# A graph network kernel on one core: loads in order of use, padded edge rows, and edge work woven into the node projection

**Profile.** One profiled execution on the slowest core, in us unless ns is written; L12 is line 12 of the kernel. 1 busy time (PEld: TensorE's weight loads), 2 busy tenths in 40 slices (PEclk: granted clock), 3 DMA queues, 4 the chain that ended last, 5 costly groups with the idle time before them and its releaser, 6 DMA issues.

```text
span 159.4 us, 2701 instructions
## 1 busy us (share of the span) xinstructions
PE 148.3 (93%) x1013; PEld 138.4 (87%) x1013; DVE 136.3 (86%) x230; ACT 109.2 (68%) x183; POOL 5.1 (3%) x22
## 2 busy tenths in 40 slices
PE   6799999999979999979999979999999989979990
PEld 6699999998959999959999959999999979956780
DVE  6983997999979999988999978998869989844974
ACT  3057822987586698769598669498596998047860
POOL 6000000000000000000000000000000000000023
PEclk9999999999999999999999999999999999999997
DMA  4999999999999999986878990049910000000002
GB/s 94 334 430 413 286 420 425 428 421 425 418 421 427 413 425 379 351 316 215 282 247 319 335 372 9 2 99 216 251 31 0 2 4 0 0 0 4 0 0 99
DMA packets 5826, 37.13 MB, mean 233 GB/s; under 512 B 1044, under 2 KB 1622, under 8 KB 2390
## 3 DMA queue, kind: packets, MB, share of 16 engines
q1 hardware_dynamic: 5593, 36.77, 62.1%
q10 hardware_dynamic: 221, 0.20, 0.5%
HBM read 36.52 MB, written 0.39 MB: 232 GB/s over the span
## 4 chain that ended last, share of the span: by engine, by line
PE 73%; DVE 15%; ACT 5%; DMA 4%; issue 1%; SPq 0%; DVEq 0%
PE bank L359 15%; PE bank L356 15%; PE bank L365 15%; PE bank L403 6%; DMA shared<-ef 4%; DVE xhat L937 3%; PE bank L481 3%; DVE w_lo L982 2%; PE bank L386 2%; PE bank L586 2%; PE bank L582 2%; PE bank L590 2%; PE bank L392 2%; ACT w_hi L753 1%; DVE stats L927 1%
## 5 line engine op out<-in xcount | busy, mean ns | idle before, releaser
L982 DVE TENSOR_TENSOR w_lo<-ring,w_hi 128x1152 fp32r<-128x1152 f32 x52 | 68.8, 1351 | 1.9 <-ACT w_hi L753 1.8
L753 ACT CAST w_hi<-ring 128x1152 fp32r<-128x1152 f32 x52 | 58.7, 1158 | 7.8 <-PE bank L365 4.3
L356 PE MATMUL bank<-w_hi,aggT_hi 128*128 128x384 f32 x84 | 19.9, 344 | 0.0
L359 PE MATMUL bank<-w_lo,aggT_hi 128*128 128x384 f32 x84 | 19.4, 338 | 0.0
L365 PE MATMUL bank<-w_hi,aggT_lo 128*128 128x384 f32 x84 | 18.9, 340 | 0.0
L356 PE MATMUL bank<-w_hi,nodesT_hi 128*128 128x384 f32 x72 | 18.0, 358 | 0.0
L359 PE MATMUL bank<-w_lo,nodesT_hi 128*128 128x384 f32 x72 | 16.6, 337 | 0.0
L365 PE MATMUL bank<-w_hi,nodesT_lo 128*128 128x384 f32 x72 | 16.4, 335 | 0.0
L359 PEld LDWEIGHTS bank<-w_lo,aggT_hi 128*128 128x128 f32 x84 | 14.9, 188 | 0.4 <-DVE w_lo L982 0.4
L356 PEld LDWEIGHTS bank<-w_hi,aggT_hi 128*128 128x128 f32 x84 | 14.7, 188 | 0.5 <-ACT aggT_hi L719 0.5
L365 PEld LDWEIGHTS bank<-w_hi,aggT_lo 128*128 128x128 f32 x84 | 14.7, 188 | 0.1
(11 more groups left out here) (153 smaller groups left out, 221.4 us busy)
## 6 DMA issues: line engine op xcount, KB each, us to landing
ring<-wstream SPq DMA_DIRECT2D x26, 1152.0 KB, 10.4
ring<-wo SPq DMA_DIRECT2D x1, 2304.0 KB, 13.0
shared<-ef SPq DMA_DIRECT2D x4, 512.0 KB, 7.5
we_sb<-we SPq DMA_DIRECT2D x1, 768.0 KB, 5.9
x_sb<-x SPq DMA_DIRECT2D x1, 384.0 KB, 6.3
out<-ring SPq DMA_DIRECT2D x3, 128.0 KB, 1.7
small<-small_in ACTq DMA_DIRECT2D x1, 161.0 KB, 5.7
brow<-bias_p SPq DMA_DIRECT2D x6, 6.0 KB
```

Of the source, the lines that this page charges most:

```text
L356: pe.matmul(bank[:, 0:HF], his[i], w_hi[:, js, i, :], start=start and i == 0, stop=False)
L359: pe.matmul(bank[:, 0:HF], his[i], w_lo[:, js, i, :], start=False, stop=False)
L753: nc.scalar.copy(w_hi[:, j % JSLOTS, :, :], ring[:, g % SLOTS, part * JU:(part + 1) * JU, :]).then_inc(hi_ready, 1)
L982: V.tensor_tensor(w_lo[:, j % JSLOTS, :, :], ring[:, g % SLOTS, part * JU:(part + 1) * JU, :], w_hi[:, j % JSLOTS, :, :].bitcast(F32), ALU ...
```

**Timings so far.**

| what | before |
|---|---|
| median time (3 runs) | 160.7 us (160.66 to 160.79) |
| profiled execution, its time and span | 161.28 us, span 159.4 us |
| PE busy | 148.3 us (93%) |
| DVE, ACT, POOL busy | 136.3, 109.2, 5.1 us |
| chain that ended last | PE 73%, DVE 15%, ACT 5%, DMA 4% |
| DMA | 37.13 MB |
| `x_sb` load, 384 KB | 6.3 us from issue to landing |
| `ring` load, 1152 KB (median) | 10.4 us from issue to landing |

**Computes.**

```python
def L0(h, src, dst, ef):                     # 128 nodes, 2048 edges, D = 768, ef is 2048 x 256
    nodes = h @ Wn.T + bn
    edge_proj = ef @ We.T + be
    for l in range(3):
        msgs = nodes[src] + nodes[dst] + edge_proj
        agg = segment_sum(msgs, dst)
        t = concatenate([nodes, agg]) @ W1[l].T + b1[l]
        t = relu(layernorm(t) * ln_g[l] + ln_b[l])
        nodes = t @ W2[l].T + b2[l] + nodes
    ...                                      # 8 heads of attention over the nodes, Wqkv, Wo
def L1(h, src, dst):                         # 12 heads of 64, attention over the edges
    ...
h = relu(layernorm(x)); x = x + L0(h, src, dst, edge_attr_256)
h = relu(layernorm(x)); x = x + L1(h, src, dst)
```

**Patch.** The edge features come in 5 parts (2, 2, 4, 4, 4 tiles) in place of 4, and each partition's row of a part is followed by 48 unused words in memory. The small constants are loaded after the first two weight groups, by SyncE; the first weight group comes in two halves with a semaphore each. GpSimd splits the bias and issues the nine `brow` loads, where VectorE split and SyncE issued. VectorE makes one-hots by one broadcast instruction per part; the source one-hots come after the layer norm and `low(0)`. ScalarE converts the destination one-hots before the square root, and the first weights before the ReLUs. On TensorE edge tiles 8 to 11, the counts and tiles 12 to 15 stand between passes of the node projection; `turn_counts` comes after a further pass; warm-up matmuls are 34 and then 20 in place of 42.

```diff
...
 HC = C // 2
 HF = D // 2
 ET = E // 128
-EF_LOADS = (0, 4, 8, 12, ET)
+EF_LOADS = (0, 2, 4, 8, 12, ET)
+EF_PARTS = len(EF_LOADS) - 1
 NH0, DH0 = 8, 96
 NH1, DH1 = 12, 64
 QG = HF // DH0
 ZG = 4
 NG = NH1 // ZG
 Z_BANKS, T_BANKS = (6, 7, 0), (4, 5, 6)
+EF_PAD = 48
+EF_ROWS = [(b - a) * DE + EF_PAD for a, b in zip(EF_LOADS, EF_LOADS[1:])]
 EPS = 1e-5
-WARM, REST = 42, 24
+WARM, REST = 34, 24
 SCALE = DH0 ** -0.5
 SLOPE = 0.2
 MASKED = -1e30
...
         in_x, in_idx, in_we, in_wo, in_small, in_bias = map(
             sem, ["in_x", "in_idx", "in_we", "in_wo", "in_small", "in_bias"])
         in_brow = [sem(f"in_brow{i}") for i in range(3)]
-        in_ef = [sem(f"in_ef{i}") for i in range(4)]
+        in_ef = [sem(f"in_ef{i}") for i in range(EF_PARTS)]
+        in_first = sem("in_first")
         in_slot = [sem(f"in_slot{i}") for i in range(SLOTS)]
         hi_ready, lo_ready, job_used = sem("hi_ready"), sem("lo_ready"), sem("job_used")
         pool_step = sem("pool_step")
...
         gagg_psum, rden_ready, scaled = sem("gagg_psum"), sem("rden_ready"), sem("scaled")
         y0_ready, y_ready, stored = sem("y0_ready"), sem("y_ready"), sem("stored")
 
+        def edge_rows(i):
+
+            n, row = EF_LOADS[i + 1] - EF_LOADS[i], EF_ROWS[i]
+            first = 128 * sum(EF_ROWS[:i])
+            return ef[first:first + 128 * row].rearrange("(p f) -> p f", p=128)[:, 0:n * DE].rearrange(
+                "p (j f) -> p j f", j=n)
+
         def bank3(b, n):
             return banks[b][:, 0:n * 128].rearrange("p (c n) -> p c n", c=n)
 
...
                     sp.wait_ge(lo_ready, 2 * (g - SLOTS) + 2)
                 sp.dma_start(ring[:, g % SLOTS, :, :], wstream[g]).then_inc(in_slot[g % SLOTS], 16)
 
+            def load_edges(i):
+                es = slice(EF_LOADS[i], EF_LOADS[i + 1])
+                sp.dma_start(ef_sb[:, es, :], edge_rows(i)).then_inc(in_ef[i], 16)
+
             sp.dma_start(idx_sb[:], idx).then_inc(in_idx, 16)
-            for i in range(4):
-                es = slice(EF_LOADS[i], EF_LOADS[i + 1])
-                sp.dma_start(ef_sb[:, es, :], ef[:, es, :]).then_inc(in_ef[i], 16)
-                if i == 0:
-                    sp.dma_start(x_sb[:], x).then_inc(in_x, 16)
-                if i == 2:
-                    load(0)
-            for g in range(1, G_N):
-                load(g)
-            sp.wait_ge(bias_split, 1)
-            sp.wait_ge(brow_zero, 1)
-            r = 0
-            for i, rows in enumerate(((L + 1) * C, (L + 1) * C, L * C)):
-
-                for p in range(3):
-                    sp.dma_start(brow[32 * i + p:32 * i + p + 1, 0:rows * 128].rearrange("o (r n) -> o r n", n=128),
-                                 bias_p[r:r + rows, p, :]).then_inc(in_brow[i], 16)
-                r += rows
+            load_edges(0)
+            load_edges(1)
+            sp.dma_start(x_sb[:], x).then_inc(in_x, 16)
+            load_edges(2)
+            sp.dma_start(ring[:, 0, 0:JU, :], wstream[0][:, 0:JU, :]).then_inc(in_first, 16)
+            sp.dma_start(ring[:, 0, JU:GU, :], wstream[0][:, JU:GU, :]).then_inc(in_slot[0], 16)
+            load_edges(3)
+            load_edges(4)
+            load(1)
+            sp.dma_start(small[:], small_in).then_inc(in_small, 16)
             sp.dma_start(we_sb[:], we).then_inc(in_we, 16)
             for g in range(G_N, GROUPS):
                 load(g)
...
                 nc.gpsimd.affine_select(out=sel[:], in_=sel[:], compare_op=ALU.not_equal, fill=1.0, base=-32 * part,
                                         pattern=[[-1, 2 * NH1]], channel_multiplier=1).then_inc(sel_ready, 1)
 
+            pool.wait_ge(in_bias, 16)
+            nc.gpsimd.tensor_copy(bias_p[:, 0, :], bias_sb[:]).then_inc(bias_split, 1)
+            pool.wait_ge(bias_split, 1)
+            nc.gpsimd.tensor_tensor(bias_r[:, 0, :], bias_sb[:], bias_p[:, 0, :], ALU.subtract).then_inc(bias_split, 1)
+            pool.wait_ge(bias_split, 2)
+            nc.gpsimd.tensor_copy(bias_p[:, 1, :], bias_r[:, 0, :]).then_inc(bias_split, 1)
+            pool.wait_ge(bias_split, 3)
+            nc.gpsimd.tensor_tensor(bias_p[:, 2, :], bias_r[:, 0, :], bias_p[:, 1, :], ALU.subtract).then_inc(bias_split, 1)
+            pool.wait_ge(bias_split, 4)
+            pool.wait_ge(in_slot[0], 16)
+            pool.wait_ge(brow_zero, 1)
+            r = 0
+            for i, rows in enumerate(((L + 1) * C, (L + 1) * C, L * C)):
+
+                for p in range(3):
+                    pool.dma_start(brow[32 * i + p:32 * i + p + 1, 0:rows * 128].rearrange("o (r n) -> o r n", n=128),
+                                   bias_p[r:r + rows, p, :]).then_inc(in_brow[i], 16)
+                r += rows
             pool.wait_ge(lo_ready, JOBS)
             nc.gpsimd.memset(ft[:, :, DH1:DH1 + 1], 1.0).then_inc(ft_ones, 1)
 
...
                                 stop=part == 1)
 
                 passes_hi(0, 0)
+                if ver == 0:
+                    edge_features(range(ET // 2, ET - 4))
+                    count_edges()
                 passes_hi(1, 0)
+                if ver == 0:
+                    edge_features(range(ET - 4, ET)).then_inc(ef_psum, 1)
+                passes_lo(0, 0)
+                passes_lo(1, 0)
+                passes_hi(0, 1)
                 if ver == 0:
                     turn_counts()
                     nodes_shift(0)
-                passes_lo(0, 0)
-                passes_lo(1, 0)
-                passes_hi(0, 1)
                 passes_lo(0, 1)
                 if ver == 0:
                     edges_product()
                 passes_hi(1, 1)
                 nodes_turn(ver, 0)
                 passes_lo(1, 1)
+
+            def count_edges():
+
+                pe.wait_ge(onehot_b, 2)
+                for j in range(ET):
+                    mm = pe.matmul(banks[6][:, 0:128], oh_srcb[:, j, :], oh_dstb[:, j, :],
+                                   start=j == 0, stop=j == ET - 1)
+                mm.then_inc(count_psum, 1)
 
             def turn_counts():
 
...
                 products(bank, j, [aggT_hi[:, k, :] for k in ks], [aggT_lo[:, k, :] for k in ks],
                          (agg_lo_ready, 2 * l + part + 1), stop=part == 1)
 
-            edge_features(range(0, ET // 2))
+            edge_features(range(0, 4))
+            keep_warm(5, 20)
+            edge_features(range(4, ET // 2))
             pe.wait_ge(consts, 3)
             xhat_turn(0)
-            edge_features(range(ET // 2, ET - 4))
-
-            pe.wait_ge(onehot_b, 2)
-            for j in range(ET):
-                mm = pe.matmul(banks[6][:, 0:128], oh_srcb[:, j, :], oh_dstb[:, j, :], start=j == 0, stop=j == ET - 1)
-            mm.then_inc(count_psum, 1)
-            edge_features(range(ET - 4, ET)).then_inc(ef_psum, 1)
             nodes_product(0, 0)
 
             for l in range(L):
...
         @block.scalar
         def _(act):
             act.dma_start(bias_sb[:], biases).then_inc(in_bias, 16)
-            act.dma_start(small[:], small_in).then_inc(in_small, 16)
 
             def std_of(n):
                 act.wait_ge(stats_ready, n + 1)
...
             act.wait_ge(consts, 3)
 
             nc.scalar.activation(spare[:], eps[:], ACT.Sqrt)
-            act.wait_ge(onehot_f, 4)
+            for i in range(EF_PARTS):
+                act.wait_ge(onehot_f, i + 1)
+                es = slice(EF_LOADS[i], EF_LOADS[i + 1])
+                ins = nc.scalar.copy(oh_dstb[:, es, :], oh_dst[:, es, :])
+            ins.then_inc(onehot_b, 1)
             std_of(0)
-            nc.scalar.copy(oh_dstb[:], oh_dst[:]).then_inc(onehot_b, 1)
-            turned_relus(0)
-            high(0)
+            act.wait_ge(in_first, 16)
+            nc.scalar.copy(w_hi[:, 0, :, :], ring[:, 0, 0:JU, :]).then_inc(hi_ready, 1)
+            turned_relu(0, 0, None, hT_hi, hT_hi_ready)
             high(1)
+            turned_relu(0, 0, None, hT, hT_ready)
+            turned_relu(0, 1, None, hT, hT_ready)
+            act.wait_ge(hT_ready, C)
+            nc.scalar.copy(hT_hi[:, HC:C, :], hT[:, HC:C, :]).then_inc(hT_hi_ready, HC)
+            high(2)
             act.wait_ge(ef_psum, 1)
             for k in range(2):
                 ins = nc.scalar.copy(ef_sumT[:, k, :], banks[k][:, 0:128])
             ins.then_inc(ef_ready, 1)
-            high(2)
             high(3)
             high(J_N)
             nodesT_high(0, 0)
...
 
             V.memset(pick[:], 0.0).then_inc(pick_ready, 1)
             V.memset(brow[:], 0.0).then_inc(brow_zero, 1)
-            dve.wait_ge(pick_ready, 1)
-            for i in range(3):
-                V.memset(pick[32 * i:32 * i + 3, i, :], 1.0).then_inc(pick_ready, 1)
             dve.wait_ge(in_idx, 16)
             dve.wait_ge(consts, 3)
             link(V.tensor_copy(idxf[:], idx_sb[:]))
-            for j in range(ET):
-                ins = V.tensor_scalar(oh_dst[:, j, :], iota[:], idxf[:, 1, j:j + 1], None, ALU.is_equal)
-                if j + 1 in EF_LOADS:
```

(32 more changed lines are left out.)

**Forecast.** TensorE was taken to bound the head; 1.4 us from an earlier start and clock, less 0.5, 0.1 and 0.2, gave 0.6 us, said as 0.8 us. Forecast 159.9 us, range 158.9 to 161.1.

**Outcome.** Slower: a run takes 1.1% more time than it did.

| | before | changed |
|---|---|---|
| median, same chip (first comparison) | 160.75 us | 162.5 us (161.78 to 163.75, 6 runs) |
| ratio | 1 | 1.0114 (0.95 interval 1.0076 to 1.0153) |
| ratio, timed again later (163.15 us against 160.8 us) | 1 | 1.014 (1.0104 to 1.0176) |
| profiled execution, time and span | 161.28, 159.4 us | 162.94, 161.1 us |
| PE busy | 148.3 us | 147.8 us |

The kernel became slower by 1.1 to 1.4%, 1.8 to 2.3 us.

What follows compares the result with a forecast made beforehand.

Steps and rivals of the forecast that it cites:

- the sum: Head of the kernel: 1.4 - 0.5 - 0.1 - 0.2 = 0.6 us gained, said as 0.8 us for an earlier clock rise.
- the strongest way to the other side: GpSimd's nine brow loads, 1.2 us each after the first weights, land near 24 us; TensorE stalls 2 us: 161.6 us.
- the likeliest case: Whole kernel: 159.9 us, with no brow stall in the terms; chance of faster 0.70.
- The start of the head: First edge features land near 5.2 us, clock rises sooner, transposes end near 11.8 instead of 13.18 us: 1.4 us gained.
- The idle time around the first hi pass: First half weight group lands near 10.3 us; w_hi and w_lo delay the lo pass to 12.8 us: 0.5 us lost.
- the source one-hots: VectorE makes them after low(0), ending near 15.2 us, just when the counts want them: 0.1 us lost.
- the degree copies: Around the edge product, degree and mask copies come about 0.2 us late.
- The second weight group does not limit: Second and third weight groups land 1 to 2 us earlier, with SyncE freed of brow, and do not limit.

**Why the prediction was wrong.**

**The main cause: the bias rows (`brow`) land too late.** I forecast 159.9 us, 0.8 us faster, and the kernel became 1.8 us slower (162.5 us, ratio 1.0114; 1.014 when timed again). The change let GpSimd issue the nine small `brow` loads only when the first weight group was in, at 12.72 us; the last landed at 24.1 us, and the bias matmuls wanted it at about 23.4 us in one execution and 21.9 us in another, where TensorE stood 1.86 us. With these loads issued as soon as the bias was split, at 7.06 us, and nothing else changed, the ratio fell to 1.0046. With them back on SyncE, which also keeps SyncE from queueing other loads for 7.08 us, it fell to 1.0023. So 0.7 to 1.2 points of the 1.1 to 1.4 went, the 0.7 with the one wait removed alone.

**The step that failed: brow was left out of the sum.** The prediction named late brow as the strongest way to the other side, with a stall of 2 us near 24 us and 161.6 us, but priced it at zero in the likeliest case. Its picture was an issue that might cost GpSimd 1.2 us each. In fact GpSimd issued faster than SyncE, nine in 4.73 us against 7.08 us, and what was late was the landing: 5.3 to 7.2 us after each issue, among SyncE's queued loads (the DMA engines' busy share is 1.0 in every stretch from 12.5 to 24 us). That the landing came near 24 us, as the prediction had it for this case, is in part luck: it counted slow issues from 11.7 us, and the issues were fast and began at 12.72 us. SyncE's loads were no quicker in the old kernel: issued from 7.85 to 14.97 us, their last part landed at 19.70 us, for a use at 20.40 us. So the old kernel had 0.7 us to spare, and the change issued the loads later while wanting TensorE to get there sooner. The price depends on the traffic: with SyncE's later loads held back to about 14 us the same late brow loads landed in 2.9 to 5.7 us, TensorE stood 0.22 us for them, and the ratio was 1.0045. The Trainium skill, "DMA: Bandwidth & Descriptors", section "Issuing engines are not separate DMA queues", says that transfers from different issuers run on the same 16 engines and interleave; these landing times agree, since the small loads took as long from GpSimd as the last ones did from SyncE (5.5 us).

**The start of the head came out right in size, with one wait that the forecast did not name.** I forecast the first edge features near 5.2 us, a clock that rises sooner, and the transposes of x done near 11.8 us instead of 13.18 us. Edge tiles 0 and 1 landed at 4.19 us and tiles 2 and 3 at 5.02 us; TensorE, at its warm-up matmuls until then, started them at 4.82 us, and 16 records took 2.00 us where the old kernel's first 32 took 5.52 us. The upper clock level is read from the pace (0.11 us a record at the upper level, 0.21 us at the lower); the page's clock row reads the same in both kernels. The trace's own clock record begins where the pace changes: at 4.76 us, at 5.24 us in the other execution, and at 10.59 us in the old kernel. The transposes ended at 12.1 us in one execution and 11.4 us in the other, a gain of 1.1 and 1.8 us where I forecast 1.4. But TensorE stood 1.51 and 0.55 us before edge tiles 4 to 7, whose last part landed at 9.32 and 8.59 us; the earlier features and the earlier clock made up for a wait that the sum did not have.

**The idle time around the first hi pass was under-sized.** I put 0.5 us and the first lo pass near 12.8 us; it started at 13.35 us in one execution and 12.63 us in the other, and TensorE's weight loader stood 0.99 and 1.00 us, in two pieces. The larger, 0.65 us for the first `w_lo`, is the one that I meant: ScalarE copies (1.15 us) and VectorE subtracts (1.36 us) only after the weights have landed, at 10.73 and 10.01 us. The other, 0.34 us before the hi pass, was not in the sum and is no load. The profile names `w_hi` for it, but with `brow` back on SyncE that copy had ended 0.5 us before, and the loader stood 0.34 us all the same. In all seven profiled executions of the new order the hi pass starts 0.39 us after ScalarE begins the first ReLU of the transposed x; in the old kernel edge tiles and counts stood between the transposes and the hi pass. The terms for the source one-hots (TensorE did not wait for them) and for the degree copies (0.2 us where brow was in time) held.

**"The second weight group does not limit" was wrong in some executions.** Its last part came at 19.28 us in one, and the loader stood 0.92 us; at 17.09 us in the next, and no time was lost. It is one late part of 16, and no queue of later loads: with SyncE paused from 5.9 to 14.97 us, and brow early, it came at 19.28 us too. With early brow and jobs that no longer need this group the ratio was 1.0016 against 1.0046; that is 0.5 us, but the intervals overlap, so these runs do not even exclude that its mean price is nothing.

**The sum, as the two executions of the changed kernel have it.** In the old kernel the hi pass of job 2 starts at 21.89 us, with 1.19 us of counts and bias ahead of it that the change moved behind; so its mark is 20.70 us. The changed kernel starts it at 20.59 us in one execution and 19.86 us in the other, 0.11 and 0.84 us ahead. Then the weight loader stands 0.92 us (`w_lo`) and 0.85 us (brow) in the first, 2.02 us (brow) in the second: 1.66 and 1.18 us behind, and the edge product does start 1.62 and 1.16 us later (25.08 and 24.62 against 23.46 us). All that follows takes 135.9 to 136.1 us in either kernel.

**What stays open.** With brow repaired the medians are 0.2 to 0.5% above the kernel before, although one such kernel has an execution at 160.39 us whose edge product starts 0.96 us sooner than in the old one. The old kernel's TensorE waited for no load after 7.01 us; in the new order it can wait for edge tiles 4 to 7, the first weights, tiles 8 to 11, the second group and brow, so each late part goes into the time. The chain that ended last goes back to brow in both executions of the changed kernel and with SyncE paused; to the first weights with brow early and with brow on SyncE; to the second group with brow early and SyncE paused; and to edge tiles 8 to 11 with the first group's weights reused. That this is why the medians stay up is argued from the traces, and fits the spread (161.78 to 163.75 us against 160.66 to 161.33 us in the same comparison, though 31 runs of the old kernel in a later comparison went from 160.24 to 161.74 us); I did not show it by itself.

Why one part of a load lags was not tried. The semaphore records show that it lags from early on: in the first execution of the changed kernel the last part came 0.6 us after the fifteenth for edge tiles 4 to 7 (9.32 and 8.72 us) and for each of the four loads after them, before it was 2.4 us for the second weight group; in the other execution the same gaps are 0.1 to 0.2 us, and with SyncE paused 1.0 to 1.2 us. That looks like one DMA engine that stays behind, and it begins before GpSimd issues its first load; the records do not name the engine. Whether the padded rows or the smaller first parts have to do with it was not tried either.

**What to carry to other kernels.**

When a change moves the issue of a load, compare the landing it will have with the new time of use, and take the landing from a load issued into equally full DMA engines: here 5 to 7 us for about 6 KB, whoever issued it. A load that nobody waits for in the profile may have only a fraction of a microsecond to spare; find out how much before you tie it to a later event. Work that is pulled forward until it meets the landing of five loads in turn can wait for the latest of 16 parts each time. A releaser that the profile names is worth a second look: if it had ended long before, something else was waited for.

**What the runs showed of the hardware that was not expected.**

- One of the 16 parts of a 1152 KB load came 2.4 us after the fifteenth (19.28 and 16.87 us) in one execution, and 0.2 us after it (17.09 and 16.90 us) in another of the same kernel.
- GpSimd issues a `brow` load in 0.51 us (median), SyncE in 0.73 us.
- The clock rose at different points of similar warm-ups. The old kernel's matmuls on ones ran at 0.11 us each for 4.66 us, stood 1.1 us, and its edge tiles still began at the lower level, up to 10.59 us; the changed kernel's ran at 0.11 us each for 3.72 us and its edge tiles began at the upper one without a gap. In the seven profiled executions with this shorter warm-up, which all begin their matmuls at 1.26 to 1.27 us, the clock record begins at 4.00, 4.76, 5.10, 5.20, 5.24, 5.27 and 6.17 us, and the one at 6.17 us was the fastest of the seven. Whether the gap or the point of time decided it was not tried.
- GpSimd took 0.29 to 0.75 us for each of the four bias splits of 66 x 128 that VectorE did in 0.22 to 0.29 us.
